# Criss-cross attention: row sets in two parts on half arrays, with the next projection among the last row pairs

## The diff under test

- Pixels stand in natural order: a unit is 8 whole rows, loaded and stored in one transfer (of all chunks, or of two). Units are taken in the order 0, 4, 1, 5, 2, 6, 3, 7.
- The apply stage is two row sets, four column sets, two row sets, in 32 pairs of lines. Each full product of 128 x 128 by 128 becomes two on half arrays: 64 partitions of values by 64 columns of probabilities, each with its own PSUM bank. The probabilities are no longer block-diagonal: ScalarE copies a set out of PSUM in one instruction, and VectorE (no longer GpSimd) makes the low half.
- The next image's projection is mixed in: one split behind each of the last eight row pairs, the other eight splits after them. The first image's projection stands ahead of the loop, and the loop covers 14 images.
- No value tile runs early. The maximum of the image's absolute values, unit by unit, is taken behind the projection.
- In DRAM the values have a row of 2C + 128 elements for each pixel, in place of two spare pixels for each line.

```diff
+    ORDER = (0, 4, 1, 5, 2, 6, 3, 7)
+    SETS = [("row", 0), ("row", 1), ("col", 0), ("col", 1), ("col", 2), ("col", 3), ("row", 2), ("row", 3)]
+    PAIRS = [(kind, 4 * n + k) for kind, n in SETS for k in range(4)]
+    COL_FROM, COL_END = 8, 24
+    DVE_QK = (1, 3, 5, 7, 9, 11, 13, 15)
-    PITCH = W + 2
-    v_dram = nc.dram_tensor("v_dram", (H, PITCH, 2 * C), F16, kind="Internal").ap()
+    PITCH = 2 * C + P
+    v_dram = nc.dram_tensor("v_dram", (H, W, PITCH), F16, kind="Internal").ap()
...
+            def columns(b, p):
+                if p >= RING:
+                    sp.wait_ge(out_mm, b * len(PAIRS) + COL_FROM + p - RING + 1)
+                for k in range(2):
+                    src = v_dram[:, 2 * p + k, 0:2 * C]
+                    sp.dma_start(v_ring[64 * k:64 * k + 64, p % RING].rearrange("p j c s -> p j (c s)"),
+                                 bass.AP(src.tensor, src.offset, [[W * PITCH, H], [HALF * PITCH, 2], [1, 2 * C]])
+                                 ).then_inc(col_loaded[p % RING], 16)
...
+                for p in range(16):
+                    columns(b, p)
+                    if following and p in (3, 5, 7, 9):
+                        next_unit(b, m, (p - 3) // 2)
+                sp.wait_ge(added, b * (2 * len(PAIRS)) + 2 * COL_END)
+                for i in range(4):
+                    store(b, m, i, slice(0, 2), stored_front[i])
+                for i in (4, 6):
+                    if following:
+                        next_unit(b, m, i)
+                        next_unit(b, m, i + 1)
+                    sp.wait_ge(added, b * (2 * len(PAIRS)) + 2 * (COL_END + 4 * (i // 2 - 1)))
+                    store(b, m, i, slice(0, 2), stored_front[i])
+                    store(b, m, i + 1, slice(0, 2), stored_front[i + 1])
+                for i in range(UNITS):
+                    store(b, m, i, slice(2, 4), stored_back[i])
...
+            def apply(b, m, q):
+                kind, p = PAIRS[q]
+                g, k4 = divmod(q, 4)
...
+                if q >= 3:
+                    pe.wait_ge(added, b * (2 * len(PAIRS)) + 2 * (q - 2))
...
+                for a in range(2):
+                    v = v_tile(m, p + 16 * a) if kind == "row" else v_ring[:, p % RING, a]
+                    for c in range(CH):
+                        first = 64 * (2 * c + a) if kind == "row" else 256 * a + 64 * c
+                        for p_part, v_part in ((0, 0), (1, 0), (0, 1)):
+                            for k in range(2):
+                                line = slice(64 * k, 64 * k + 64)
+                                turned = pt[line, g % PT_RING, p_part, P * k4 + 64 * a:P * k4 + 64 * a + 64]
+                                last = pe.matmul(ps[:, out_bank(q) + k, first:first + 64],
+                                                 v[line, c, P * v_part:P * v_part + P], turned,
+                                                 start=(p_part == 0 and v_part == 0), stop=(v_part == 1))
+                last.then_inc(out_mm, 1)
...
+                for q in range(COL_END):
+                    if q % 4 == 0:
+                        transposes(b, q // 4 + 2)
+                    apply(b, m, q)
+                for i in range(8):
+                    apply(b, m, COL_END + i)
+                    if following:
+                        qk_split(b + 1, i, False)
+                if following:
+                    for s in range(8, SPLITS):
+                        qk_split(b + 1, s, False)
+                    pe.wait_ge(added, b * (2 * len(PAIRS)) + 2 * len(PAIRS))
...
+            def probabilities_high(b, g):
+                act.wait_ge(pt_mm, b * len(SETS) + g + 1)
...
+                act.activation(pt[:, g % PT_RING, 0], ps[:, pt_bank(g), :], ACT.Copy).then_inc(pt_hi, 1)
...
+                for g in range(2, len(SETS)):
+                    probabilities_high(b, g)
+                if following:
+                    act.wait_ge(out_mm, b * len(PAIRS) + COL_END)
+                    queries_and_keys(b + 1, 1 - m, False)
...
+            def probabilities_low(b, g):
+                dve.wait_ge(pt_hi, b * len(SETS) + g + 1)
+                dve.tensor_tensor(pt[:, g % PT_RING, 1], ps[:, pt_bank(g), :], pt[:, g % PT_RING, 0],
+                                  ALU.subtract).then_inc(pt_lo, 1)
...
+                for q in range(COL_END):
+                    add(b, m, q)
+                    if q % 4 == 0:
+                        probabilities_low(b, q // 4 + 2)
+                for i in range(8):
+                    add(b, m, COL_END + i)
+                    if following:
+                        split_next(b + 1, 1 - m, i, False)
+                        if i % 2 == 1:
+                            qk_rest(b + 1, 1 - m, i // 2)
```

More of the change, by code:

```diff
@@ L48, in criss_cross @@
     PIX = H * W
-    assert CQ == 64 and H == W == 64 and C == CH * P and bqk.shape[0] == P
+    assert CQ == 64 and H == W == 64 and C == CH * P and bqk.shape[0] == P and B % 2 == 0
     UNITS = 8
[L51 to L59, removed]
-    EXP_AT = 5
[L61 to L70, removed]
+    ORDER = (0, 4, 1, 5, 2, 6, 3, 7)
+    U_PIX = 8 * W
+    SPLITS = 2 * UNITS
+    S_PIX = U_PIX // 2
+    TILES = HALF
+    GROUPS = 8
+    SETS = [("row", 0), ("row", 1), ("col", 0), ("col", 1), ("col", 2), ("col", 3), ("row", 2), ("row", 3)]
+    PAIRS = [(kind, 4 * n + k) for kind, n in SETS for k in range(4)]
+    COL_FROM, COL_END = 8, 24
+    RING = 4
+    PT_RING = 4
+    SETS_AT = (24, 28)
+    EXP_AT = 5
     AHEAD = 3
-    SETS_AT = (24, 28)
-    TURN_LATE = 1
-    EARLY_AMAX = 1
+    DVE_QK = (1, 3, 5, 7, 9, 11, 13, 15)
     STATS = 12
-    PITCH = W + 2
-    v_dram = nc.dram_tensor("v_dram", (H, PITCH, 2 * C), F16, kind="Internal").ap()
+    PITCH = 2 * C + P
+    v_dram = nc.dram_tensor("v_dram", (H, W, PITCH), F16, kind="Internal").ap()
     with ExitStack() as ctx:
@@ L85, in sem, with shared @@
             return ctx.enter_context(nc.semaphore(name))
+        def shared(*tensors):
+            made = []
+            for name, shape, dt in tensors[:-1]:
+                with nc.sbuf_tensor(name, shape, dt) as t:
+                    made.append(t)
+            name, shape, dt = tensors[-1]
+            return made + [sb(name, shape, dt)]
         wv_hi = sb("wv_hi", [P, CH, C], F32R)
@@ L181, in criss_cross @@
         x_loaded = [sem(f"x_loaded{i}") for i in range(UNITS)]
-        stored = [[sem(f"stored{c}{q}") for q in range(4)] for c in range(2)] + \
-            [[sem(f"stored{c}")] * 4 for c in range(2, CH)]
+        stored_front = [sem(f"stored_front{i}") for i in range(UNITS)]
+        stored_back = [sem(f"stored_back{i}") for i in range(UNITS)]
         hi_split = sem("hi_split")
@@ L243, in by_row, with split_pixels @@
[L243 to L259, removed]
+        def split_pixels(s):
+            return U_PIX * ORDER[s // 2] + S_PIX * (s % 2)
@@ L269, in pt_bank @@
[L269 to L300, removed]
-            else:
-                n = sum(not by_pool(r) for r in range(s + 1))
-                eng.wait_ge(lo_split, b * DVE_SPLITS + n)
@@ new lines, in criss_cross, with wait_qk_split, wait_v_split @@
+        N_DVE = len(DVE_QK)
+        N_POOL = SPLITS - N_DVE + SPLITS
+        def wait_qk_split(eng, b, s):
+            eng.wait_ge(hi_split, b * (2 * SPLITS) + s + 1)
+            n = sum(by_dve(s) == by_dve(i) for i in range(s + 1))
+            if by_dve(s):
+                eng.wait_ge(lo_split, b * N_DVE + n)
+            else:
+                eng.wait_ge(lo_split_pool, b * N_POOL + n)
+        def wait_v_split(eng, b, s):
+            eng.wait_ge(hi_split, b * (2 * SPLITS) + SPLITS + s + 1)
+            eng.wait_ge(lo_split_pool, b * N_POOL + SPLITS - N_DVE + s + 1)
@@ new lines, in wait_qk_slot, with wait_v_slot @@
+        def wait_qk_slot(eng, b, s, first):
+            if s >= 4:
+                eng.wait_ge(qk_mm, b * SPLITS + s - 3)
+            elif not first and s < 2:
+                eng.wait_ge(v_mm, b * TILES - 2 + 2 * s)
+            elif not first:
+                eng.wait_ge(pt_mm, b * len(SETS))
+        def wait_v_slot(eng, b, s):
+            if s < 2:
+                eng.wait_ge(qk_mm, b * SPLITS + SPLITS - 3 + s)
+            else:
+                eng.wait_ge(v_mm, b * TILES + 2 * s - 2)
@@ L392, in _ @@
-            if B > 2:
-                with sp.Fori(0, B - 2, 2) as b:
-                    for m in range(2):
-                        image(b + m, m, True)
+            def image(b, m, following):
+                for v in range(TILES):
+                    sp.wait_ge(v_hi, b * TILES + v + 1)
+                    sp.wait_ge(v_lo, b * TILES + v + 1)
+                    r = tile_row(v)
+                    for k in range(2):
+                        sp.dma_start(v_dram[2 * r + k, :, 0:2 * C].rearrange("w (c s) -> w c s", c=CH),
+                                     v_tile(m, r)[64 * k:64 * k + 64]).then_inc(v_stored, 16)
+                sp.wait_ge(v_stored, b * (TILES * 32) + TILES * 32)
```

(173 more changed lines are left out.)

431 lines of the change are left out of this document (143 added, 288 removed).

## The program it belongs to

```python
q = jnp.einsum('bchw,oc->bohw', x, Wq) + bq[None, :, None, None]
k = jnp.einsum('bchw,oc->bohw', x, Wk) + bk[None, :, None, None]
v = jnp.einsum('bchw,oc->bohw', x, Wv) + bv[None, :, None, None]
e_h = jnp.einsum('bchw,bcgw->bhwg', q, k)        # same column, diagonal masked with -1e30
e_w = jnp.einsum('bchw,bchu->bhwu', q, k)        # same row
att = jax.nn.softmax(jnp.concatenate([e_h, e_w], axis=3), axis=3)
out_h = jnp.einsum('bcgw,bhwg->bchw', v, att[..., :h])
out_w = jnp.einsum('bchu,bhwu->bchw', v, att[..., h:])
return gamma[0] * (out_h + out_w) + x
```

## Where the time went without the edit

| what | value |
|---|---|
| time, median of 3 runs | 3634.85 us (3630.35 to 3652.61) |
| the profiled execution's own time | 3636.92 us |
| its span | 3635.1 us |
| TensorE (PE) busy | 3124.2 us, 86% |
| VectorE (DVE) busy | 2283.0 us, 63% |
| ScalarE (ACT) busy | 1952.8 us, 54% |
| GpSimd (POOL) busy | 1407.7 us, 39% |
| DMA | 577.63 MB, mean 159 GB/s |
| chain of waits, largest shares | PE 64%, issue 9%, DMA 9%, DVE 6% |

### Its profile

One profiled execution on the slowest core, in us unless ns is written; L12 is line 12 of the kernel. 1 busy time (PEld: TensorE's weight loads), 2 busy tenths in 40 slices (PEclk: granted clock), 3 DMA queues, 4 the chain that ended last, 5 costly groups with the idle time before them and its releaser, 6 DMA issues.

```text
span 3635.1 us, 67569 instructions
## 1 busy us (share of the span) xinstructions
PE 3124.2 (86%) x24064; PEld 2678.0 (74%) x24064; DVE 2283.0 (63%) x2648; ACT 1952.8 (54%) x3347; POOL 1407.7 (39%) x903
## 2 busy tenths in 40 slices
PE   6988989898897988979879798897978979789796
PEld 5777777777777777777767777787777877778776
DVE  5566665766657656576565765657556575565755
ACT  4645556455564555645456454565545645456453
POOL 4434344333344333443334433344333443344432
PEclk9999999999999999999999999999999999999998
DMA  4392653927539275392743927448283482835736
GB/s 142 82 267 88 169 187 86 294 61 183 178 84 290 58 182 177 91 287 62 191 166 91 284 61 209 146 121 256 70 211 132 126 252 70 228 121 134 238 76 203
DMA packets 514379, 577.63 MB, mean 159 GB/s; under 512 B 37344, under 2 KB 431072, under 8 KB 514016
## 3 DMA queue, kind: packets, MB, share of 16 engines
q1 hardware_dynamic: 493536, 539.36, 51.4%
q10 hardware_dynamic: 20480, 33.57, 3.4%
HBM read 270.80 MB, written 268.44 MB: 148 GB/s over the span
## 4 chain that ended last, share of the span: by engine, by line
PE 64%; issue 9%; DMA 9%; DVE 6%; ACT 4%; POOL 4%; ACTq 2%; SPq 1%; DVEq 0%; POOLq 0%
PE ps L413 14%; PE ps L414 14%; PE ps L415 14%; DMA v_ring<-v_dram 8%; PE ps L467 6%; PE ps L468 5%; PE ps L517 4%; PE ps L519 4%; PE ps L518 4%; POOL split_lo L311 3%; DVE xs L756 2%; ACT split_hi L539 2%; ACTq L546 2%; DVE split_lo L311 1%; DVE more_lo L311 1%
## 5 line engine op out<-in xcount | busy, mean ns | idle before, releaser
L311 POOL TENSOR_TENSOR split_lo<-xs,split_hi 128x1024 fp32r<-128x1024 f32 x288 | 743.6, 2584 | 1227.7 <-ACT split_hi L539 958.3
L413 PE MATMUL ps<-wv_hi,split_hi 128*128 128x512 f32 x2048 | 829.2, 405 | 104.4 <-POOL split_lo L311 104.4
L706 DVE SCALAR_TENSOR_TENSOR v_rows<-ps,v_mul,v_rows 128x512 f16<-128x512 f32 x512 | 376.6, 748 | 723.9 <-ACT v_rows L598 721.9
L415 PE MATMUL ps<-wv_hi,split_lo 128*128 128x512 f32 x2048 | 825.9, 403 | 0.0
L414 PE MATMUL ps<-wv_lo,split_hi 128*128 128x512 f32 x2048 | 823.3, 402 | 0.0
L598 ACT ACTIVATE v_rows<-ps,v_mul 128x512 f16<-128x512 f32 x512 | 346.0, 682 | 543.6 <-PE ps L415 542.3
L539 ACT ACTIVATE split_hi<-xs 128x1024 fp32r<-128x1024 f32 x368 | 385.7, 1052 | 387.3 <-PE ps L415 296.0
L413 PEld LDWEIGHTS ps<-wv_hi,split_hi 128*128 128x128 f32 x2048 | 396.1, 193 | 211.9 <-issue 106.2
L517 PE MATMUL ps<-pt,v_ring 128*128 128x128 f16 x2048 | 383.2, 229 | 193.3 <-DMA v_ring<-v_dram 171.3
L766 DVE SCALAR_TENSOR_TENSOR xs<-ps,out_mul,xs 128x512 f32<-128x512 f32 x512 | 369.2, 775 | 256.6 <-PE ps L519 256.1
L414 PEld LDWEIGHTS ps<-wv_lo,split_hi 128*128 128x128 f32 x2048 | 395.6, 193 | 95.6
(11 more groups left out here) (91 smaller groups left out, 6220.8 us busy)
## 6 DMA issues: line engine op xcount, KB each, us to landing
xs<-x_dram SPq DMA_DIRECT2D x256, 512.0 KB, 8.4
v_dram<-v_rows SPq DMA_DIRECT2D x1024, 128.0 KB, 2.4
v_ring<-v_dram SPq DMA_DIRECT2D x512, 256.0 KB, 6.4
out_dram<-xs SPq DMA_DIRECT2D x256, 512.0 KB, 6.5
k_high<-k_high ACTq DMA_DIRECT2D x128, 128.0 KB, 2.6
k_low<-k_low ACTq DMA_DIRECT2D x128, 128.0 KB, 3.0
wv_t_sb<-wv_t_dram SPq DMA_DIRECT2D x1, 1024.0 KB, 6.8
wv_sb<-wv_dram SPq DMA_DIRECT2D x1, 1024.0 KB, 9.5
```

The lines of the kernel that those rows point to most:

```text
L311: eng.tensor_tensor(by_row(slot("lo", s)), x_tiles(m, rows_of(s)), by_row(slot("hi", s)).bitcast(F32), ALU.subtract).then_inc(lo_split_poo ...
L413: pe.matmul(dst, lh, rh, start=(c == 0), stop=False)
L415: last = pe.matmul(dst, ll, rh, start=False, stop=(c == CH - 1))
L706: dve.scalar_tensor_tensor(out=v_tile(m, t)[:, :, P:2 * P], in0=v_bank(t), scalar=v_mul[:, 0:1], in1=v_tile(m, t)[:, :, 0:P], op0=ALU.mult ...
```

## Expected

It took VectorE's work to bound the stretch: 78 us plus 12 us gives 90, plus 6 us for value tiles 96 instead of 112. Fifteen images gain 16 us each, 240 us, so 3395 us, range 3230 to 3610.

## Measured

New time over old: 1.141, so slower.

The changed kernel takes 4144.3 us (median of 4 runs, 4140.7 to 4152.7) against 3632.6 us of the kernel before in the same comparison: 1.141 times the time, 95% interval 1.135 to 1.146. The change made it slower by 512 us, or 32 us an image. The profiled execution's span is 4150.9 us.

A forecast was written before the change was run, and what follows sets the result against it.

The forecast's parts named there:

- laying the projection under the last row pairs fills its waits: Next image's projection, 52 us with no engine full: mixed with the last row pairs, its waits are filled, leaving VectorE's work.
- 78 us of VectorE's work: Row sets, columns and projection of an image: adds 48.5 us, low splits 12.6, low rests 12, probabilities' low halves 4.5.
- 12 us of waiting: Added to VectorE's 78 us for column loads that meet full DMA engines and for the loop's end.
- 112 us ahead of the similarities: Stretch before the change: row sets 25 us, column sets 35 us, next projection up to its similarities 52 us.
- 16 us that I saw an image win: Forecast gain of each of fifteen images, from 96 us instead of 112; 240 us in all.
- column loads meet full DMA engines: Column sets: DMA engines full, 0.94 busy at 231 GB/s; covered with the loop's end by 12 us.
- the 90 us that I allowed: Row sets, columns and projection after the change: VectorE's 78 us plus 12 us for column loads and loop's end.
- The rival that I named, half arrays as dear as full ones: Apply stage: 61 ns a half-array matmul, 2.9 us a pair, kernel near 3780 us; slower by over 1% given 0.14.
- My term for the two value tiles that no longer run early: Two value tiles move into the value stage, about 6 us, making 96 us of the 90.
- fit under VectorE's 1.5 us: Apply stage: a pair's 48 half-array matmuls, replacing 24 full ones of twice the columns, assumed to fit under VectorE's time.

## Looking back

### Why the prediction was wrong

I forecast 3395 us, faster by 6.6%; it became 4144 us, slower by 14%.

**The main cause: a ring that the order of VectorE's program closed.** I had written that laying the projection under the last row pairs fills its waits. That step failed. The projection goes by units of two splits. ScalarE makes the high half of a split and VectorE or GpSimd the low half (here the low split), TensorE multiplies, ScalarE takes the high part of the queries and keys out of PSUM, and VectorE their low part, the rest. In the changed kernel VectorE makes a low split only right before it is needed, with the rest of the preceding unit ahead of it; that rest waits for TensorE and ScalarE, and TensorE waits for the low split behind it. Projection units go one by one, at 10.4 us a unit among the row pairs. With VectorE's low splits two ahead, and nothing else changed, the kernel took 3744.5 us in place of 4144.3: 400 of the 512 us lost. TensorE's waits for VectorE's low splits fell from 380 us to 51 us.

VectorE idled 3.69 us at a rest while the next low split, 2.4 us of work that did not need that rest, stood behind it. The Trainium skill states in the page "PSUM — Partial Sum Buffer", section "Engine vs sequencer instructions", that the queues of ScalarE, VectorE and GpSimd are strictly first in, first out; this trace agrees, by those 3.69 us.

**The sum of VectorE's work was right, its waits were not.** I summed 78 us of VectorE's work from the rows: 64 adds, 8 low splits, 16 rests, 6 low halves. By the profile of the changed kernel they are 64 x 0.757 + 8 x 1.71 + 16 x 0.75 + 6 x 0.68 = 78.2 us. To them I added 12 us of waiting, and this is the term that was mis-sized: measured were 515.8 / 16 = 32.2 us ahead of the rests, for ScalarE's high parts, and 388.5 / 16 = 24.3 us ahead of the adds, for TensorE's applied tiles, together 56.5 us. A sum of busy time bounds a stretch from below. How near the stretch comes to it is decided by the order in which each engine waits, and the code showed that order: the loop that made low splits up to three ahead of the rests is gone from VectorE's part, while ScalarE and GpSimd kept theirs.

**The stretch that I compared with was too long.** I put 112 us ahead of the similarities before the change, from windows of one image. From its first row add to its last rest that image took 109.2 us; the mean of 15 images is 62.1 + 41.4 = 103.5 us. Every second image, the one whose stretch holds the end of the two-image loop, took 105 to 110 us, the others 99 to 101 us, and mine was of the longer kind. So about 6 of the 16 us that I saw an image win were not there to be won.

**Full DMA engines: seen, but not carried through.** I did say that column loads meet full DMA engines. But the 90 us that I allowed counts the columns by VectorE's 32 adds, 24.8 us, and leaves their waits to the 12 us. From the first to the last column add they took 38.3 us before the change and 46.6 us after it, and still 45.9 us with the low splits ahead. With half of the column bytes left out as well they took 32.7 us and the kernel took 3539.1 us; with a third of the apply products left out instead they took 45.5 us and the kernel 3728.1 us. So transfers bound the columns, not TensorE. Why they take some 7 us longer than before is read from the traces and not tested: the kernel before has 22.7 us of row adds ahead of its columns, with the DMA share at 0.93 to 0.97, and the changed kernel 12.0 us at 0.72 to 0.80 (four images each), so more of the next image's loads fall among the columns. The pieces of the column loads are also half as long.

**The rival that I named, half arrays as dear as full ones, did not come about.** At 61 ns each a pair would have taken 2.9 us. TensorE's timeline of the changed kernel shows two row pairs, of 48 half-array products each (start us, us, count at the end):

```profile
1582.41 0.88 PE L432 MATMUL ps<-pt,v_rows 64*128 64x64 f16 x48
...
1589.38 1.46 PE L432 MATMUL ps<-pt,v_rows 64*128 64x64 f16 x48
```

A pair takes 0.88 us where the granted clock was 1.00, and 1.46 us where it was 0.50 (windows of these two stretches). In the first, the products of the two halves start 3 to 4 ns apart and the next two 29 to 30 ns later, where in the row sets before a full product of twice the columns started every 56 ns. The Trainium skill states in "TensorEngine Tiling (Array Packing)", section "Key Properties", that tiles operate independently and that different tiles can load weights and multiply in parallel; these starts agree.

**The clock is no main cause.** The mean granted clock fell from 0.960 to 0.850, and it was 0.61 in the columns of one image, where TensorE was busy 22 of 46 us. But with the low splits ahead and two of three products the mean was 0.845, and that kernel took 3728.1 us, 416 us less than the changed one.

**What is left.** With the low splits ahead an image takes 6.4 us more than before (231.0 for 224.6 us): 7.6 us more in the columns and 9.3 us more from the last rest to the first value tile, less 10.2 us in the row pairs and the projection; the value stage is as long as it was. So the row pairs and the projection did gain, in part by the two value tiles that left the projection, and the columns took most of it back. My term for the two value tiles that no longer run early was 6 us. That they and the later start of the row similarities make up the 9.3 us is argued from their place, and not tested. Mixing itself is worth 30 us once the ring is open: without it, low splits ahead, the kernel took 3774.9 us.

### What to carry to other kernels

When work of two stages is woven together, write down each engine's program as a list and look for an instruction that waits for another engine ahead of one that the other engine needs: a missing look-ahead of two or three turns makes a ring, and every engine's share of busy time falls while none has more to do. Busy sums tell how short a stretch can be; the order of waits tells how long it will be. Before work is moved out of a stretch, ask what that stretch waits for: here one that was bound by transfers did not get shorter when a third of its products were left out. Ask as well which transfers ran beneath the work that is moved, for they stay.

### What the runs showed of the hardware

Half-array products on the two halves of the partitions, with a PSUM bank for each half, ran 48 in 0.88 us at a granted clock of 1.00 (2.4 GHz) and in 1.46 us at 0.50 (1.2 GHz); I had only taken them to fit under VectorE's 1.5 us. Where TensorE idled more while it waited for column tiles, the granted clock was lower: 0.61 over the column stretch of the changed kernel, busy 22 of 46 us, against 0.92 in the columns of the kernel before, busy 24 of 41.5 us:

```profile
core 0: us, PE busy (x) PEld busy (x) DVE busy (x) ACT busy (x) POOL busy (x), PEclk, DMA share, GB/s
1332.00:1373.50 41.50, 23.99 (x368) 22.17 (x365) 23.02 (x32) 11.45 (x24) 11.62 (x8) 0.92 0.96 248
```

No run changes the idling alone.
